# Keeping the contraction tiles innermost in two binarized weight matrices

**Trace summary.** The page is one execution under the profiler, slowest core; times in us unless marked ns, Lnnn a source line. Parts: engine busy times, 40 slices in busy tenths (PEclk is TensorE's granted clock), DMA queues, the critical chain, the costliest instruction groups (busy, mean ns, idle before and its releaser), DMA issues.

```text
span 2802.4 us, 33574 instructions; the slowest of 8 cores (2786.3 to 2802.4 us)
## 1 busy us (share of the span) xinstructions
PE 2554.8 (91%) x12400; PEld 1181.1 (42%) x12400; DVE 1381.1 (49%) x1454; ACT 742.8 (27%) x1053; POOL 289.3 (10%) x410
## 2 busy tenths in 40 slices
PE   6999987998889947399999999999999999999998
PEld 3554443544444423144444444444443444444443
DVE  4666644455678517933241302203159656675562
ACT  2443343322222106413233132131221221122110
POOL 1111101222212210000000000000003111211100
PEclk9999998999999979599999999999999999999999
DMA  8555355555455268440225212112440112111210
GB/s 187 168 159 158 128 173 182 202 185 176 162 184 190 103 133 127 72 114 1 90 47 104 69 34 79 46 46 91 79 113 16 68 68 75 39 52 61 76 61 31
DMA packets 137121, 290.59 MB, mean 104 GB/s; under 512 B 41088, under 2 KB 82432, under 8 KB 128768
## 3 DMA queue, kind: packets, MB, share of 16 engines
q1 hardware_dynamic: 92224, 185.14, 20.7%
q0 software_dynamic: 44736, 103.30, 14.7%
HBM read 215.00 MB, written 104.86 MB: 114 GB/s over the span
## 4 chain that ended last, share of the span: by engine, by line
PE 74%; DVE 14%; issue 5%; DMA 3%; ACT 3%; DVEq 0%; POOL 0%; ACTq 0%; SPq 0%; POOLq 0%
PE ff_ph L1091 15%; PE ff_po L1106 14%; PE at_fe L507 10%; PE at_fe L472 9%; PE fg_ps L1465 4%; PE fg_pm L1492 4%; PE fg_po L1492 4%; PE at_fe L458 4%; PE fg_ps L1441 3%; DVE fg_msk L1592 3%; DVE at_dg L759 3%; PE fg_po L1499 2%; PE fg_pm L1499 2%; DVE ff_a L1213 2%; DVE at_ein L726 2%
## 5 line engine op out<-in xcount | busy, mean ns | idle before, releaser
L1106 PE MATMUL ff_po<-ff_sw,ff_hC 128*128 128x512 fp8e4 x2048 | 459.2, 385 | 51.1 <-ACT ff_sw L1175 51.1
L507 PE MATMUL at_fe<-at_fT,at_aT 128*128 128x512 bf16 x2048 | 467.3, 388 | 5.7 <-ACT at_est L554 5.7
L1091 PE MATMUL ff_ph<-ff_xc,ff_sw 128*128 128x512 bf16 x2048 | 450.3, 381 | 24.0 <-ACT ff_hC L1137 20.9
L1106 PEld LDWEIGHTS ff_po<-ff_sw,ff_hC 128*128 128x128 bf16 x2048 | 201.0, 99 | 298.2 <-issue 68.6
L1091 PEld LDWEIGHTS ff_ph<-ff_xc,ff_sw 128*128 128x128 fp8e4 x2048 | 199.9, 98 | 268.2 <-issue 35.4
L507 PEld LDWEIGHTS at_fe<-at_fT,at_aT 128*128 128x128 bf16 x2048 | 202.8, 100 | 248.8 <-issue 28.5
L472 PE MATMUL at_fe<-at_fC 128*128 128x512 bf16 x1152 | 265.0, 387 | 2.0 <-ACT at_fC L608 1.0
L1137 ACT ACTIVATE ff_hC<-ff_ph,ff_b,ff_a 128x512 bf16<-128x512 f32 x256 | 197.3, 776 | 226.6 <-PE ff_ph L1091 226.5
L1465 PE MATMUL fg_ps<-fg_xn,fg_win 128*128 128x512 bf16 x1024 | 232.8, 381 | 0.0
L1526 ACT ACTIVATE fg_acts<-fg_ps,fg_binc 128x512 bf16<-128x512 f32 x128 | 87.5, 687 | 493.0 <-DVE fg_dec L1610 485.9
L1242 DVE RECIPROCAL ff_st<-ff_st 128x1 f32<-128x1 f32 x32 | 5.2, 164 | 392.1 <-ACT ff_st L1143 392.1
(11 more groups left out here) (144 smaller groups left out, 2493.7 us busy)
## 6 DMA issues: line engine op xcount, KB each, us to landing
at_ein<-e_h SPq DMA_DIRECT2D x64, 1024.0 KB, 6.2
e_h<-at_est POOLq DMA_DIRECT2D x72, 512.0 KB, 3.9
at_xt<-x SPq DMA_DIRECT2D x32, 512.0 KB, 6.6
at_xr<-x POOLq DMA_DIRECT2D x32, 512.0 KB, 5.3
x1p_h<-at_xr POOLq DMA_DIRECT2D x32, 512.0 KB, 3.1
ff_xo<-x1p_h SPq DMA_DIRECT2D x32, 512.0 KB, 5.5
x_h<-ff_xo SPq DMA_DIRECT2D x32, 512.0 KB, 2.8
fg_xo<-x_h SPq DMA_DIRECT2D x32, 512.0 KB, 6.1
```

Source lines behind the costliest of these rows:

```text
L507: ins = tensor.matmul(pfe[i % 2][:, n * 512:(n + 1) * 512], aT[s % 2][:, t * 2048 + b * 512 + r * 128:t * 2048 + b * 512 + (r + 1) * 128], ...
L1091: ins = tensor.matmul(ph[r % 2][:], sw1[:, k * T + j * 128:k * T + (j + 1) * 128], xc[:, (q % 2) * 4096 + k * 512:(q % 2) * 4096 + (k + 1) ...
L1106: ins = tensor.matmul(po[i % 2][:, n * 512:(n + 1) * 512], hC[:, j * 512 + s * 128:j * 512 + (s + 1) * 128], sw2[:, j * 1024 + n * 512:j * ...
```

**Old kernel.**

| | before |
|---|---|
| median of 3 runs | 2803.54 us (2802.43 to 2807.5) |
| profiled execution, its own time | 2803.95 us |
| span of its slowest core | 2802.4 us (cores: 2786.3 to 2802.4) |
| PE busy | 2554.8 us, 91% |
| DVE busy | 1381.1 us, 49% |
| ACT busy | 742.8 us, 27% |
| chain that ended last, largest shares | PE 74%, DVE 14%, issue 5%, DMA 3%, ACT 3% |

**Reference program.**

```python
def _binarize(w):
    alpha = mean(abs(w), axis=1, keepdims=True)
    return alpha * sign(w)

def _L0_ffn_ref(x, w1, b1, w2, b2):      # w1 (4096, 1024), w2 (1024, 4096)
    h = einsum('bsd,hd->bsh', x, _binarize(w1)) + b1
    h = gelu(h, approximate=False)
    return einsum('bsh,dh->bsd', h, _binarize(w2)) + b2

xn = _layernorm(x)
x = x + _L0_attn_ref(xn, L0_attn_W, L0_attn_b) + _L0_ffn_ref(xn, ...)   # layer 0
xn = _layernorm(x)
x = x + _L1_attn_ref(xn, ...) + _L1_ffn_ref(xn, ...)                    # layer 1
```

**Change tried.** On the host both matrices are laid out anew, so that a chunk is one contiguous run of 4096 elements on each partition, with the contraction tile as the innermost index (8 of `w1`, 4 of `w2`). The loads, the absolute sums and the signs read and write a chunk in line. TensorE's operands become views of `sw1` and `sw2` in which neighbouring elements lie 8 bytes apart (stationary, `sw1`) and 4 bytes apart (moving, `sw2`), where they were 1 byte apart.

```diff
--- before.py
+++ after.py
@@ -89,9 +89,9 @@
     _ = inp["L1_attn_Wk"]
     c["Wn"] = cont(inp["L0_attn_W"].astype(f32))
     c["b_col"] = cont(inp["L0_attn_b"].astype(f32).reshape(8, 128).T)
-    c["w1T"] = cont(inp["L0_ffn_w1"].astype(f32).T)
+    c["w1T"] = cont(inp["L0_ffn_w1"].astype(f32).reshape(T, NKT, 128).transpose(2, 0, 1).reshape(128, NKT * T))
     c["b1_col"] = cont(inp["L0_ffn_b1"].astype(f32).reshape(32, 128).T)
-    c["w2T"] = cont(inp["L0_ffn_w2"].astype(f32).T)
+    c["w2T"] = cont(inp["L0_ffn_w2"].astype(f32).reshape(D, 8, 4, 128).transpose(3, 1, 0, 2).reshape(128, NTT * D))
     c["b2_row"] = cont(inp["L0_ffn_b2"].astype(f32).reshape(1, 1024))
     c["WvT"] = cont(inp["L1_attn_Wv"].astype(f32).T)
     c["WoT"] = cont(inp["L1_attn_Wo"].astype(f32).T)
@@ -121,8 +121,8 @@
 
 CONST_SPECS = {
     "Wn": ([1024, 1024], F32), "b_col": ([128, 8], F32),
-    "w1T": ([1024, 4096], F32), "b1_col": ([128, 32], F32),
-    "w2T": ([4096, 1024], F32), "b2_row": ([1, 1024], F32),
+    "w1T": ([128, NKT * T], F32), "b1_col": ([128, 32], F32),
+    "w2T": ([128, NTT * D], F32), "b2_row": ([1, 1024], F32),
     "WvT": ([1024, 1024], F32), "WoT": ([1024, 1024], F32),
     "fr_col": ([128, 8], F32), "WinT": ([1024, NTILE * 128], F32),
     "bin_col": ([128, NTILE], F32), "WoutT": ([NTILE * 128, 1024], F32),
@@ -930,6 +930,8 @@
 
     sw1 = at("sw1", NKT * T, F8, 0)
     sw2 = at("sw2", NTT * 1024, F8, 32 * K)
+    sw1_n = sw1[:].rearrange("p (n k) -> p k n", k=NKT)
+    sw2_n = sw2[:].rearrange("p (c n j) -> p c j n", c=8, j=4)
     wst = at("wst", 4 * 4096, BF16, 64 * K)
     xc = at("xc", 2 * NKT * 512, BF16, 128 * K)
     hC = at("hC", NTT * 512, BF16, 144 * K)
@@ -1033,11 +1035,9 @@
                 gpsimd.wait_ge(act_s, c - 3)
             w = wst[:, (c % 4) * 4096:(c % 4 + 1) * 4096]
             if c < 8:
-                gpsimd.dma_start(out=w.rearrange("p (k n) -> p k n", k=NKT),
-                                 in_=d["d_w1T"].rearrange("(k p) n -> p k n", p=128)[:, :, c * 512:(c + 1) * 512]).then_inc(ld_w1[c], 16)
+                gpsimd.dma_start(out=w, in_=d["d_w1T"][:, c * 4096:(c + 1) * 4096]).then_inc(ld_w1[c], 16)
             else:
-                gpsimd.dma_start(out=w.rearrange("p (j n) -> p j n", j=4),
-                                 in_=d["d_w2T"].rearrange("(j p) n -> p j n", p=128)[:, 4 * c - 32:4 * c - 28, :]).then_inc(ld_w2[c - 8], 16)
+                gpsimd.dma_start(out=w, in_=d["d_w2T"][:, (c - 8) * 4096:(c - 7) * 4096]).then_inc(ld_w2[c - 8], 16)
 
         gpsimd.wait_ge(act_s, 16)
         gpsimd.dma_start(out=fg_wv[:].rearrange("p (k n) -> p k n", k=NKT),
@@ -1088,7 +1088,7 @@
                 if r >= 2:
                     tensor.wait_ge(act_h, r - 1)
                 for k in range(NKT):
-                    ins = tensor.matmul(ph[r % 2][:], sw1[:, k * T + j * 128:k * T + (j + 1) * 128],
+                    ins = tensor.matmul(ph[r % 2][:], sw1_n[:, k, j * 128:(j + 1) * 128],
                                         xc[:, (q % 2) * 4096 + k * 512:(q % 2) * 4096 + (k + 1) * 512],
                                         start=(k == 0), stop=(k == NKT - 1))
                 ins.then_inc(pe_h, 1)
@@ -1105,7 +1105,7 @@
                                 tensor.wait_ge(act_h, NTT * q + max(j + 1, NTT - 2))
                         ins = tensor.matmul(po[i % 2][:, n * 512:(n + 1) * 512],
                                             hC[:, j * 512 + s * 128:j * 512 + (s + 1) * 128],
-                                            sw2[:, j * 1024 + n * 512:j * 1024 + (n + 1) * 512],
+                                            sw2_n[:, j // 4, j % 4, n * 512:(n + 1) * 512],
                                             start=(j == 0), stop=(j == NTT - 1))
                     if s == 0 and n == 0 and q:
                         turn(i - 1)
@@ -1124,8 +1124,8 @@
         def sign1(c):
             scalar.wait_ge(ld_w1[c], 16)
             scalar.wait_ge(dve_1, c + 1)
-            scalar.activation(out=sw1[:].rearrange("p (k n) -> p k n", k=NKT)[:, :, c * 512:(c + 1) * 512],
-                              in_=wst[:, (c % 4) * 4096:(c % 4 + 1) * 4096].rearrange("p (k n) -> p k n", k=NKT), func=AF.Sign, saturate=False).then_inc(act_s, 1)
+            scalar.activation(out=sw1[:, c * 4096:(c + 1) * 4096],
+                              in_=wst[:, (c % 4) * 4096:(c % 4 + 1) * 4096], func=AF.Sign, saturate=False).then_inc(act_s, 1)
 
         def gelu(q, j):
             r = NTT * q + j
@@ -1172,7 +1172,8 @@
         for c in range(8):
             scalar.wait_ge(ld_w2[c], 16)
             scalar.wait_ge(dve_2, c + 1)
-            scalar.activation(out=sw2[:, c * 4096:(c + 1) * 4096], in_=wst[:, (c % 4) * 4096:(c % 4 + 1) * 4096], func=AF.Sign, saturate=False).then_inc(act_s, 1)
+            scalar.activation(out=sw2[:, c * 4096:(c + 1) * 4096],
+                              in_=wst[:, (c % 4) * 4096:(c % 4 + 1) * 4096], func=AF.Sign, saturate=False).then_inc(act_s, 1)
         for q in range(NCH):
             if q:
                 for j in range(NTT):
@@ -1195,7 +1196,7 @@
             if c >= 2:
                 vector.wait_ge(pe_a, c - 1)
             vector.tensor_reduce(out=sum1[:, (c % 2) * 512:(c % 2 + 1) * 512],
-                                 in_=wst[:, (c % 4) * 4096:(c % 4 + 1) * 4096].rearrange("p (k n) -> p n k", k=NKT),
+                                 in_=wst[:, (c % 4) * 4096:(c % 4 + 1) * 4096].rearrange("p (n k) -> p n k", k=NKT),
                                  op=ALU.add, axis=AX.X, apply_absolute_value=True).then_inc(dve_1, 1)
 
         def alpha1(c):
@@ -1205,7 +1206,7 @@
 
         def size2(c):
             vector.wait_ge(ld_w2[c], 16)
-            w = wst[:, (c % 4) * 4096:(c % 4 + 1) * 4096].rearrange("p (j n) -> p n j", j=4)
+            w = wst[:, (c % 4) * 4096:(c % 4 + 1) * 4096].rearrange("p (n j) -> p n j", j=4)
             if c == 0:
                 vector.tensor_reduce(out=sum2[:], in_=w, op=ALU.add, axis=AX.X, apply_absolute_value=True).then_inc(dve_2, 1)
             else:
```

**Effect.** The edit hardly moved the run time (-0.49%).

The changed kernel takes 2791.11 us, against 2804.59 us for the kernel before in the same comparison; the ratio is 0.9951 with a 95% interval of 0.9934 to 0.9969. It is 0.5% faster.

What follows compares the result with a forecast made beforehand. VectorE was taken to bound the kernel where the change acts. Sums giving back 20 and 2.5 us, with 0 to 6 us considered for loads, made 23 us less: 2780 us, range 2770 to 2800.

Steps and rivals of the forecast that it cites:

- eight sums of VectorE: Chain stretch over the second matrix: contiguous absolute sums fall from 7.1-7.2 us to 4.9 or 4.4, giving back 20 us.
- The loads of the second matrix: Later chunks land 8.4 us after being asked for; 23 us of steps cover that unless loads overlap; 0 to 6 us off.
- The forecast's sum of 23 us: Total gain forecast for the kernel, from 20 us in the second matrix's sums and 2.5 us in the first's.
- a shorter second sum: First matrix, right behind the wait for the loads: its second absolute sum, made contiguous, gives back another 2.5 us.
- earlier landings, of the first chunks: Start of the stage: longer runs may let the first chunks land some us earlier; no size given.
- The signs gained nothing: Sign instructions: no gain, 3.61 us when written in runs of 512 and 3.62 in line.
- The stationary loads stay hidden: TensorE's 2048 stationary loads, elements eight bytes apart: somewhat slower ones stay hidden, overlapping the matmul before; no cost.
- the moving read: TensorE's 2048 moving operands, elements four bytes apart: a slower read would not stay hidden; no cost in the sum.
- The rival that it named: Second matrix's matmuls: moving read at half rate, 2048 x 0.22 us more, about 3230 us; chance of slower overall 0.26.

**Why the time fell inside the range, and for which reasons it did not fall further.**

The main cause of the outcome: contiguous absolute sums and faster loads took 32.4 us off the path, and TensorE's moving read with elements 4 bytes apart gave 18.4 us back. The kernel went from 2804.6 to 2791.1 us, ratio 0.9951. With the moving operand alone made contiguous again the kernel took 2775 us and its matmuls 215.8 ns instead of 225.8. With nothing but TensorE's strided reads put into the kernel before, it took 16 us more than before.

**That the second matrix's stage is bound by eight sums of VectorE was right.** Forecast were 4.4 to 4.9 us a sum and 20 us in all; a sum takes 4.43 us and the stretch from the first sum to the last sign went from 67.0 to 45.5 us, 21.5 less. The rate taken from the contiguous reduction of float32 in the attention stage (1.19 ns an element) was a little pessimistic: 4430/4096 = 1.08 ns.

**The loads of the second matrix, for which 0 to 6 us were set aside, took nothing.** They kept up: the 45.5 us hold eight sums of 4.43 and seven additions of 1.24 us and only about 1.4 us of gaps. The forecast's sum of 23 us, 20 and 2.5, held no deduction for them either.

**The first matrix was mis-sized: 2.5 us forecast, 10.9 us found.** With the first matrix alone put back to its old layout, loads and sums, the changed kernel is back within 0.1% of the kernel before, and the stretch up to the second matrix's sums is 112.6 us instead of 101.2. The forecast counted a shorter second sum only. The trace shows that most of the wait ahead of it also went: the sum of the second chunk starts 6.5 us after that of the first (14.4 before, one core), so TensorE hardly stands between the first and the second chunk any more. The first chunk came no sooner, and ScalarE's first sign now waits for the load of `b1`, which landed in 30.2 us instead of 14.6 on that core. The forecast did name earlier landings, of the first chunks, but gave them no microseconds. How the 10.9 us divide between loads and sums was not measured.

**The signs gained nothing, as forecast**: 3.6 us each, before and after. An instruction that reads in steps of 8 bytes, so that the signs can lie contiguous for TensorE, takes 3.8.

**The stationary loads stay hidden, as forecast**: they grew from 98 to 113 ns, and the matmuls over them stayed at 216 ns.

**The step that failed is the moving read, whose cost stood in the sum as zero.** It costs 10.0 ns in each of 2048 matmuls: 20.5 us, of which 18.4 show on the path; most of the rest fills waits that TensorE had anyway (11.7 us before, 9.1 after, for normalized rows). The forecast said that a slower read would not be hidden and that no row showed such a stride, and then left it out of the sum. The rival that it named, half rate at this step, was the right mechanism at the wrong size. In a kernel that read the moving operand in another step in each block of tokens, half rate came at a step of 8 bytes (451.6 ns), not at 4. The Trainium skill, SBUF — State Buffer, the note on cachelines in the section "Door 1: The DMA port swizzle", gives lines of 16 bytes, asks for two hits in a line for full bandwidth and puts the stride that is free at 16 elements of one byte. The times by step agree on the line of 16 bytes (16 and 32 bytes take 899.7 and 917.3 ns) and not on the hits: four elements to a line already cost 4.6%, two cost half the rate. The measurement decides.

That the time lay in the range of 2770 to 2800 us is in part luck, owed to two errors that stood against each other: the gain was 32.4 us where 23 were forecast, and the cost 18.4 where none was. Of the two halves of the change, the second matrix's is worth nothing that can be told from noise (a kernel with only that half has a ratio of 0.9993 to the one before, 0.9983 to 1.0003), and nearly all of the 0.5% is the first matrix's.

**What to carry to other kernels.**

A layout that suits the engine which passes over the data once must be priced at the engine that reads it in every block: 21.5 us won once in the sums, 10 ns lost in each of 2048 matmuls. Count the lines of 16 bytes that a moving operand touches, times 1.76 ns, and compare it with the pitch of the matmul (measured here with fp8 alone). Put the stride where it costs little or is hidden, here at the sign instruction (0.2 us each, the kernel at 2775 us) or at the stationary load. When a stretch behind a load shrinks, look whether the wait for the load itself moves too, and who pays for it in the other queue.

**What the runs showed of the hardware.**

The times of matmuls of 512 fp8 columns fit a moving read of 1.76 ns for each 16-byte line on a partition, at steps of 4, 8 and 16 bytes alike (225.8, 451.6 and 899.7 ns for 128, 256 and 512 lines). Fp8 elements 1 or 2 bytes apart run at the full 215.8 ns for 512 columns.

At steps of 16 and 32 bytes TensorE's granted clock fell to its lower level, 1.2 GHz, though the engine counts as busy all the time. In the windows view (us, PE busy, PEld, DVE, ACT, POOL, then PEclk), with a step of 8 bytes and then one of 16:

```profile
1535.00:1634.00 99.00, 99.00 (x234) 25.96 (x233) 15.99 (x23) 0.89 (x3) 0.00 (x0) 1.00 0.10 32
1725.00:1925.00 200.00, 200.00 (x245) 29.86 (x244) 16.60 (x25) 0.88 (x3) 0.00 (x0) 0.50 0.05 16
```

The same view has 0.50 for a step of 32 (2014 to 2220 us). The pitch was the same on both sides of the fall. The first 32 matmuls at a step of 16 took 28.80 us, 900 ns each, with the clock at 1.00 for about the first 5 us of them; the next 96 took 86.38 us, also 900, all at 0.50. And a line took 1.76 ns at steps of 4 and 8 bytes, with the clock at 1.00, as at a step of 16 with 0.50. So the line rate did not follow TensorE's clock here. In the blocks of matmuls of the first matrix behind these stretches the granted clock was 1.00 again.

Stationary loads of 128 fp8 columns took 98 ns at steps of 1 to 4 bytes, 113 at 8, 143 to 144 at 16 to 64, and 173 at 128, all hidden behind matmuls with a pitch of 216 to 217 ns.
